# Two attentions joined to the stages around them in one block each: barriers removed, the next stage's first product moved ahead of the last denominators

**Profile.** How to read it: one execution, slowest core, us unless ns; L and a number is a source line. 1 busy time by engine, 2 the same in 40 slices (tenths; PEclk the granted TensorE clock), 3 DMA queues, 4 the chain that set the end, 5 groups by cost and what they waited for, 6 DMA issues and landing times. The chain is left out here.

```text
span 2172.7 us, 49733 instructions
## 1 busy us (share of the span) xinstructions
PE 2043.0 (94%) x21372; PEld 862.2 (40%) x21372; DVE 1556.8 (72%) x1901; ACT 1392.7 (64%) x1660; POOL 359.8 (17%) x354
## 2 busy tenths in 40 slices
PE   8998999799999999999879999999699999999986
PEld 3444444243443443433334545454233333333332
DVE  5565654599898898899945333332389999999967
ACT  3233222799989989899733313131299999999825
POOL 3242332000000000002122121211013410000004
PEclk9999999899999999999979999999899999999988
DMA  5675364628557665586243101030277877778531
GB/s 197 212 273 193 112 178 137 143 56 179 112 117 158 131 133 128 120 179 156 46 120 114 59 20 59 21 83 20 63 158 171 185 167 163 163 168 176 137 126 78
DMA packets 170841, 283.02 MB, mean 130 GB/s; under 512 B 19113, under 2 KB 121969, under 8 KB 158450
## 3 DMA queue, kind: packets, MB, share of 16 engines
q1 hardware_dynamic: 158082, 188.50, 30.7%
q0 software_dynamic: 12528, 91.23, 21.0%
HBM read 116.89 MB, written 71.50 MB: 87 GB/s over the span
## 5 line engine op out<-in xcount | busy, mean ns | idle before, releaser
L1208 ACT ACTIVATE att_pt<-att_sc 128x1024 f32<-128x1024 f32 (+1 forms) x1216 | 1094.5, 1056 | 43.9 <-PE att_sc L1126 14.2
L1251 DVE TENSOR_TENSOR att_acc<-att_acc,att_pt 128x1024 f32<-128x1024 f32 (+2 forms) x752 | 838.7, 1174 | 94.6 <-ACT att_pt L1208 72.2
L1122 PE MATMUL att_sc<-const_shared_q,const_shared_k 97*32 97x512 f16 x4096 | 284.5, 384 | 23.5 <-PEq L548 17.2
L1122 PE MATMUL att_sc<-keys_ctx_q,keys_ctx_k 97*32 97x512 f16 x4096 | 280.9, 380 | 7.3 <-ACT att_pt L1208 7.0
L1140 PE MATMUL att_po<-att_pt,const_shared_v 128*32 128x512 f32 x2048 | 265.0, 593 | 0.0
L1140 PE MATMUL att_po<-att_pt,keys_ctx_v 128*32 128x512 f32 x2048 | 264.9, 593 | 0.0
L1220 POOL DMA_DIRECT2D att_pt<-att_pt x87 | 75.6, 869 | 1028.6 <-PE att_po L1140 1028.6
L1122 PEld LDWEIGHTS att_sc<-const_shared_q,const_shared_k 97*32 97x32 f16 x4096 | 98.7, 96 | 262.8 <-issue 133.7
L1122 PEld LDWEIGHTS att_sc<-keys_ctx_q,keys_ctx_k 97*32 97x32 f16 x4096 | 99.0, 95 | 242.9 <-issue 119.0
L1251 DVE TENSOR_TENSOR att_acc<-att_pt 128x1024 f32<-128x1024 f32 (+1 forms) x96 | 108.8, 1174 | 29.1 <-ACT att_pt L1208 25.8
L1790 DVE TENSOR_TENSOR ffn_htl<-ffn_h,ffn_hth 128x512 f16<-128x512 f32 x64 | 47.6, 748 | 97.1 <-POOL ffn_hth L1719 97.1
(11 more groups left out here) (291 smaller groups left out, 2885.8 us busy)
## 6 DMA issues: line engine op xcount, KB each, us to landing
att_pt<-att_pt POOLq DMA_DIRECT2D x87, 1024.0 KB, 8.2
VC<-ctx_v SPq DMA_DIRECT2D x16, 1024.0 KB, 4.5
KH<-ctx_kh SPq DMA_DIRECT2D x16, 512.0 KB, 3.0
KL<-ctx_kl SPq DMA_DIRECT2D x16, 512.0 KB, 4.1
const_xa<-in_x_dram SPq DMA_DIRECT2D x8, 1024.0 KB, 7.3
const_shared_v<-VC SPq DMA_DIRECT2D x8, 1024.0 KB, 8.3
keys_ctx_v<-VC SPq DMA_DIRECT2D x8, 1024.0 KB, 9.0
const_shared_k<-KH SPq DMA_DIRECT2D x16, 384.0 KB, 10.7
```

The lines of the kernel that those rows point to most:

```text
L1122: mm = pe.matmul(sc[keys, 2 * (u % SLOTS) + h, cut:CH], seg.k[0:SK, kt // TT, head, kt % TT * P + band * D:kt % TT * P + (band + 1) * D], ...
L1208: act.activation(exps(i)[:, 2 * pair:2 * pair + 2, cut:CH], sc[:, 2 * (u % SLOTS):2 * (u % SLOTS) + 2, cut:CH], ACT.Exp, scale=EXP_SCALE). ...
L1251: dve.tensor_tensor(a[:, heads, cut:CH], other[:, heads, cut:CH], p[:, heads, cut:CH], ALU.add).then_inc(add_done, 1)
```

**Timings so far.**

| | us |
|---|---|
| median of 3 runs | 2169.79 |
| lowest, highest | 2168.64, 2171.61 |
| the profiled execution, its own time | 2175.53 |
| the profiled execution, its span | 2172.7 |
| TensorE busy in it | 2043.0 (94%) |
| VectorE busy | 1556.8 (72%) |
| ScalarE busy | 1392.7 (64%) |
| mean granted TensorE clock | 0.975 of full speed |

**Computes.**

```python
x = x + xattn0(layernorm(x), ctx)      # causal self-attention + attention to the context, summed, then @ Wp + bp
x = x + ffn0(layernorm(x))             # (gelu(x @ W1[7] + b1[7]) @ W2[7] + b2[7]) * softmax(x @ Wr.T)[:, 7]
x = x + xattn1(layernorm(x), ctx)      # attention to the context, then @ Wo + bo
x = x + quantised(x)                   # round(x / sx) @ round(rhs / sr) * sx * sr, scales = absmax / 127
```

**Patch.** The exact shifts and the attention behind them now share a block with the stage that follows the attention, in both layers, so no barrier stands between these three; the one between the token projection and the first exact shifts stays. What the barrier guarded is now waited for one by one: `last_output` (VectorE has written the last output) and `all_stored` (the stores of it have landed). The semaphores are cleared by GpSimd in parts, while other engines work. The first group of the next stage's first product is issued on TensorE ahead of the last denominators. In layer 0 the first tokens come during the attention into the memory of the shared values (`load_tokens`), and the bias bp is added to them by accumulating DMAs (`add_bias`), where before they were loaded behind the barrier and GpSimd added the bias. The low part of the output shares memory with `y_self`, with a wait for the store before `y_self` is written again. The loads of the router's weights and of the biases are started at `last_output`; bp and weight piece 2 come behind them, where they came ahead. On VectorE the split of weight piece 1 now comes behind the first layer norm.

```diff
@@ -107,20 +107,31 @@
         handle = self.nc.alloc_semaphore(f"{self.name}_{name}")
-        self.used.append(handle)
+        self.used.append((self.name, handle))
...
-def clear_semaphores(nc):
-    with nc.Block() as block:
-        @block.gpsimd
-        def _(pool):
-            nc.clear_and_free_semaphores(Stage.used)
-    Stage.used.clear()
+class Over:
+    def __init__(self, y_done, outputs, stored, denominators):
+        self.y_done, self.outputs, self.stored, self.denominators = y_done, outputs, stored, denominators
+    def last_output(self, eng):
+        eng.wait_ge(self.y_done, self.outputs)
+    def all_stored(self, eng):
+        for sem, value in self.stored:
+            eng.wait_ge(sem, value)
+def region(nc, block):
+    return nullcontext(block) if block else nc.Block()
@@ -504,6 +515,7 @@
             pe.transpose(self.turned[:], self.most[:], self.const["ident"][:]).then_inc(self.turned_done, 1)
+        pe.wait_ge(self.reloaded, 16 * len(self.first_units))
@@ -540,12 +552,12 @@
-def exact_shifts(nc, name, const, scr, sets):
+def exact_shifts(nc, name, const, scr, sets, block=None, spent=()):
...
         parts = [ExactShifts(s, const, scr, f"set{k}", *x) for k, x in enumerate(sets)]
-        with nc.Block() as block:
+        with region(nc, block) as block:
@@ -558,6 +570,8 @@
             def _(pool):
+                if spent:
+                    nc.clear_and_free_semaphores(spent)
@@ -928,7 +942,7 @@
-def attention(nc, name, const, scr, units, loaded, slots, depth, pairs, pairs_last, spare=(), product=None, io=None, opening=None, lent=None):
+def attention(nc, name, const, scr, units, loaded, slots, depth, pairs, pairs_last, spare=(), product=None, io=None, opening=None, lent=None, block=None, spent=()):
@@ -1002,7 +1016,7 @@
         yh = lent[1][:].bitcast(F16).rearrange("p (k n) -> p k n", n=CH) if lent else s.sb("yh", [P, slots, CH], F16)
-        yl = s.sb("yl", [P, slots, CH], F16)
+        yl = y_self.bitcast(F16).rearrange("p k (a n) -> p k a n", a=2)[:, :, 0, :] if lent else s.sb("yl", [P, slots, CH], F16)
@@ -1044,11 +1058,13 @@
+        over = Over(y_done, outs(NC - 1), [(sem, 32 * len(range(k, stores(len(units) - 1), len(stored)))) for k, sem in enumerate(stored)], None)
...
-        with nc.Block() as block:
+        with region(nc, block) as block:
@@ -1077,6 +1093,10 @@
+                def load_tokens(w):
+                    wait_alone(sp, s.sp_passed, pv_done, ends[w])
+                    opening.load_tokens(sp, io)
@@ -1094,12 +1114,9 @@
                     work.append((ends[w] + LAG_LOADED, load_opening, w))
+                    work.append((ends[-2] + LAG_LOADED, load_tokens, len(units) - 2))
...
                     do(w)
-                if opening:
-                    sp.wait_ge(opening.rest_loaded, 16 * opening.REST)
-                for k, sem in enumerate(stored):
-                    sp.wait_ge(sem, 32 * len(range(k, stores(len(units) - 1), len(stored))))
@@ -1183,7 +1200,7 @@
                     values(i)
-                rest()
+                over.denominators = rest
@@ -1224,6 +1243,8 @@
                             pieces += 1
+                if opening:
+                    opening.add_bias(pool, io)
@@ -1271,6 +1292,9 @@
                     dve.wait_ge(o_copied, c + 1)
+                    v = outs(c) // QC
+                    if lent and not unit(c).final and v:
+                        dve.wait_ge(stored[(v - 1) % len(stored)], 32 * ((v - 1) // len(stored) + 1))
@@ -1451,17 +1476,20 @@
-                load_x(0)
-                sp.dma_start(bp[:], row_of(io["L0_xattn_bp"])).then_inc(p_loaded, 16)
...
                 sp.sem_inc(y_loaded, 32)
-                load_piece(2)
+                sp.sem_inc(x_loaded, 16)
+                ended.last_output(sp)
...
                 sp.dma_start(b2[:], row_of(io["L0_ffn_b2"][eid])).then_inc(b_loaded, 16)
+                ended.all_stored(sp)
+                sp.dma_start(bp[:], row_of(io["L0_xattn_bp"])).then_inc(p_loaded, 16)
+                sp.wait_ge(free["y"], nth("y", -1, TT - 1))
+                load_piece(2)
@@ -1512,7 +1540,7 @@
                     if k == "y":
-                        if j == 0:
+                        if j == 0 and i >= 0:
@@ -1593,8 +1621,12 @@
+                pe.wait_ge(opening.wl_done, opening.PIECES)
+                pe.wait_ge(opening.rest_loaded, 16 * opening.REST)
...
                     group(-1, "y", j, True, alone=True)
+                    if j == 0:
+                        ended.denominators()
@@ -1694,6 +1726,8 @@
                 act.sem_inc(wh_done, 1)
+                ended.last_output(act)
+                act.wait_ge(opening.rest_loaded, 16 * opening.REST)
@@ -1734,10 +1768,14 @@
+                ended.last_output(pool)
...
                 pool.wait_ge(p_loaded, 16)
-                add_bias(0)
-                over_turns(pool, turn, squares)
+                turn(0, True, False)
+                nc.clear_and_free_semaphores(spent)
+                for i in range(1, NX):
+                    turn(i, False, i == NX - 1)
+                squares(NX)
@@ -1766,8 +1804,14 @@
                         dve.wait_ge(done["y"], nth("y", i, j))
-                        dve.wait_ge(xb_done, nth("y", i, j))
-                        dve.scalar_tensor_tensor(out=xa[:, j, :], in0=bank, scalar=1.0 / WS, in1=xa[:, j, :], op0=ALU.mult, op1=ALU.add).then_inc(free["y"], 1)
+                        if i >= 0:
+                            dve.wait_ge(xb_done, nth("y", i, j) - TT)
+                        elif j == 0:
+                            dve.wait_ge(opening.x_ready, 16 * TT)
+                        elif j == 2:
+                            ended.all_stored(dve)
+                        rest = (xa if i >= 0 else opening.x0)[:, j, :]
+                        dve.scalar_tensor_tensor(out=xa[:, j, :], in0=bank, scalar=1.0 / WS, in1=rest, op0=ALU.mult, op1=ALU.add).then_inc(free["y"], 1)
@@ -1877,10 +1921,11 @@
                 dve.sem_inc(wl_done, 1)
-                split(1)
+                ended.last_output(dve)
...
                 norm_of(xa, 0)
+                split(1)
@@ -1899,7 +1944,9 @@
         self.ya = [k[:, n] for n in range(2)]
+        self.x0 = v[:].rearrange("p (t a) c -> p t (a c)", t=TT)
         self.w_loaded, self.rest_loaded, self.ws_done, self.wh_done, self.wl_done = s.sems("w_loaded rest_loaded ws_done wh_done wl_done")
+        self.x_loaded, self.x_ready = s.sems("x_loaded x_ready")
@@ -1909,6 +1956,15 @@
+    def load_tokens(self, sp, io):
+        sp.wait_ge(self.wl_done, self.PIECES)
+        sp.dma_start(self.x0, io["x"].rearrange("b t c -> (b t) c").rearrange("(n t p) c -> n p t c", t=TT, p=P)[0]).then_inc(self.x_loaded, 16)
+    def add_bias(self, pool, io):
+        pool.wait_ge(self.x_loaded, 16)
+        for t in range(TT):
+            pool.dma_start(out=self.x0[:, t, :], in_=row_of(io["L0_xattn_bp"]), accum_op=ALU.add).then_inc(self.x_ready, 16)
@@ -1978,16 +2034,16 @@
         top_r, scale_r, inv_r = (s.sb(n, [P, CT], F32) for n in ("top_r", "scale_r", "inv_r"))
-        pre_x = pre.x0
-        x = [pre_x] + [s.sb(f"x{c}", [P, TT, C], F32) for c in range(1, NX)]
+        top, inv, back = (s.sb(n, [P, TT], F32) for n in ("top", "inv", "back"))
+        scale = s.sb("scale", [P, 2, TT], F32)
+        layer_norm_buffers(s)
...
         ya = [pre.ya, [s.sb(f"ya{n}", [P, CT, CH], F16) for n in "hl"]]
-        top, inv, back = (s.sb(n, [P, TT], F32) for n in ("top", "inv", "back"))
-        scale = s.sb("scale", [P, 2, TT], F32)
-        layer_norm_buffers(s)
+        pre_x = pre.x0
+        x = [pre_x] + [s.sb(f"x{c}", [P, TT, C], F32) for c in range(1, NX)]
@@ -2048,6 +2105,8 @@
                         mm.then_inc(y_done, 1)
+                        if c == 0 and j == 0:
+                            ended.denominators()
@@ -2318,20 +2377,25 @@
                 project_tokens(nc, io, scr, const, segments, first_units, start, bp)
-            exact_shifts(nc, "exa0", const, scr, [(T, own, True, 0, [first_units[1]]), (TC, ctx0, False, 1, [first_units[0]])])
-            attention(nc, "att0", const, scr, [(seg, n) for k, n in enumerate(order) for seg in (segments[k % 2], segments[2])], [segments[0], segments[2]], 2, 5, ((2, 3), (7, 8), (12, 13)), ((2, 3), (6, 7)),
-                      io=io, opening=Opening(s, memory), lent=(xa, bp))
-        clear_semaphores(nc)
+            joint = ExitStack()
+            block = joint.enter_context(nc.Block())
+            exact_shifts(nc, "exa0", const, scr, [(T, own, True, 0, [first_units[1]]), (TC, ctx0, False, 1, [first_units[0]])], block)
+            spent = [sem for name, sem in Stage.used if name in ("ctx", "start", "tok")]
+            opening = Opening(s, memory)
+            over = attention(nc, "att0", const, scr, [(seg, n) for k, n in enumerate(order) for seg in (segments[k % 2], segments[2])], [segments[0], segments[2]], 2, 5, ((2, 3), (7, 8), (12, 13)), ((2, 3), (6, 7)),
```

(22 more changed lines are left out.)

**Forecast.** TensorE was taken to bound most slices, but where the change acts, the chain across a stage's end, with TensorE idle. Gains of 3 + 7 + 6 = 16 us gave 2154 us, range 2146 to 2163.

**Outcome.** Change in run time: -1.2%.

The changed kernel takes 2144.57 us (median of 4 runs, 2139.0 to 2148.2), beside 2169.22 us (2166.73 to 2171.61) for the kernel before: ratio 0.9879, 95% interval [0.9862, 0.9896], 24.65 us less.

A forecast was written before the change was run, and what follows sets the result against it.

The forecast's parts named there:

- The shifts' barriers: At the two starts of attention behind the exact shifts: 1.5 us for each barrier removed, 3 us in all.
- The first attention's end: First attention into feed-forward: small loads land by about 1103.5 against 1111.35, 8 us left, 7 us after the clock deduction.
- TensorE's clock: At the first attention's end: 1 us taken off the gain for TensorE's clock after its new idle time.
- The second attention's end: Second attention into quantised product: first residual 6.3 us earlier, later residuals keep most of it, 6 us gained.
- The feared stall: Waiting for stores before y_self is written stalls VectorE over 2.5 us in each of seven later context units; time 2175 us.

**Why the prediction had the direction right and the size too small.**

The forecast was 16 us less, as 3 us for the exact shifts, 7 for the first attention's end and 6 for the second's; 24.65 us less were measured. Their main cause: at the ends of the two attentions, engines no longer stand idle behind a barrier for data that can be there already. Timed apart, each way round, the end of the first attention is worth 9 to 13 us (the kernel with only the shifts joined took 5.0 us less than the kernel before, with this end joined as well 18.0 us less), the end of the second 8 to 12 us (16.9 us less with the shifts and this end), and the two barriers between exact shifts and attention 5.0 us. Taken away from the whole, 26 us by the same measure, the two ends are 9 and 8 us; added, 13 and 12. Each figure for an end is uncertain by some 3 to 5 us, so where a step failed is read from the traces. The term that was mis-sized most is that of the first attention's end.

- **The shifts' barriers, forecast as 3 us** (1.5 us for each, an estimate that no row stood behind). Right in kind, perhaps somewhat small: 5.0 us (3.0 to 6.9) timed alone; 1.6 and 2.8 us in the traces. The rest of the two waits of TensorE, 9.1 and 3.8 us, is the tail of the stage ahead, whose barrier stayed, as was forecast.

- **The first attention's end, forecast as 7 us. This step failed, and by most.** It held that the scaled bias (bq, which the copies of the turned tokens wait for), could come only 15.8 us after the last output, because SyncE needed 11.7 us to issue the small loads, 8.73 of them for the router's four. That was read off a queue that had 1 MB of tokens, bp and a 1 MB weight piece ahead of these loads. With the tokens already there and the weight piece behind, the four took 2.74 us, and the whole series 5.6 (1086.07 to 1091.65); the last of these loads had landed 10.1 us after the last output (1094.75), and the bias was scaled 11.2 us after it. The proof that the queue did it: with the tokens' load put ahead of them again the four took 6.07 us, and in the kernel before, barriers and all, 2.59 us once they stood first. So the bias came 4.6 us ahead of the forecast, of the 7.9 by which the stretch from the last denominators' product to the router's first product (35.2 us before, 20.3 after) beat it (14.9 us less against 7). Another 1.8 us came behind the scaled bias, because TensorE had turned the tokens by then (from the bias to the router's product 5.4 us before, 3.6 after). 0.6 us lay ahead of the last output, where the denominators' product ran faster, and 1 us is what had been taken off for the clock. In the timed runs less of this shows, 9 to 13 us.

  And the small loads were not the last link of the chain in either trace. Before, the last of them landed at 1110.6, and the bias was scaled at 1111.35 without any idle time before it, since VectorE was busy with the layer norm until 1111.4; ScalarE's copies then waited for TensorE, not for the bias. After, VectorE ended the layer norm at 1093.7, the loads had landed at 1094.75, and it was busy until 1095.9 with the split of weight piece 1 (2.28 us), which the change had put between the norm and the bias. ScalarE waited 4.47 us for the bias there, so some 1 us of the 11.2 is the split's.

- **TensorE's clock, forecast as a loss of 1 us there.** No loss against the kernel before shows, and ahead of the last output there was a gain. Each row below is one stretch: start and end, its length, the busy us (and number of instructions) of TensorE, its weight loads, VectorE, ScalarE and GpSimd, then the granted clock, the DMA share and GB/s. Before (from the last values' product to the last output, from there to the router's first products; then the same for the second attention, where the last stretch ends behind the fourth residual):

```profile
1077.50:1087.71 10.21, 1.75 (x12) 0.16 (x8) 8.80 (x16) 0.60 (x1) 0.00 (x0) 0.71 0.00 0
1087.71:1117.00 29.29, 16.97 (x74) 8.78 (x74) 13.48 (x26) 6.99 (x9) 5.45 (x5) 0.67 0.58 145
2061.00:2070.43 9.43, 1.91 (x8) 0.18 (x8) 7.85 (x12) 0.48 (x1) 0.00 (x0) 0.71 0.00 0
2070.43:2090.00 19.57, 15.88 (x60) 5.56 (x61) 11.33 (x18) 1.28 (x1) 0.00 (x0) 0.79 0.63 242
```

  and after:

```profile
1075.00:1084.68 9.68, 8.36 (x48) 3.33 (x42) 8.89 (x17) 0.60 (x1) 0.00 (x0) 1.00 0.00 0
1084.68:1101.00 16.32, 8.34 (x81) 5.92 (x80) 12.91 (x26) 7.02 (x9) 0.52 (x1) 0.87 0.78 194
2038.10:2047.06 8.96, 8.17 (x43) 2.71 (x40) 8.20 (x13) 1.88 (x2) 0.00 (x0) 1.00 0.00 0
2047.06:2060.00 12.94, 10.44 (x40) 3.82 (x40) 12.43 (x25) 0.21 (x1) 0.00 (x0) 0.87 0.82 301
```

  Before, TensorE worked for 1.75 us of the 10.21 ahead of the last output, and the granted clock was 0.71; after, with the product that was moved ahead, it is busy for 8.36 of 9.68 us, and the clock is 1.00. So the denominators' eight matmuls took 1.06 us instead of 1.70 (1.07 instead of 1.91 at the second end), and the twelve products of the feed-forward's first group 0.38 us each instead of 0.63 (in both kernels the later ones took 0.38). 0.63 against 0.38 are the two levels, 1.2 and 2.4 GHz. The Trainium skill, "TensorE: Matmul & The Clock Gate", section "What's actually happening", calls the slow level the default that activity lifts; these rows agree. Behind the first end's idle time the low clock did come, but no more than before: TensorE waited 5.7 us for the layer norm and then turned the tokens at a granted clock of 0.50, as it had before behind a wait of 4.6 us. At the second end TensorE now waits 2.5 us for a stored output, and the products behind that wait took up to 0.63 us each.

- **The second attention's end, forecast as 6 us.** The mechanism was right: the first residual was expected 6.3 us earlier against the last output and came 6.7 us earlier (9.2 to 2.5 us). What was mis-sized is what comes with it. The forecast let the later residuals lose a little of the lead; they gained, since TensorE was no longer behind: the first to the fourth residual took 7.8 us (2049.6 to 2057.4) instead of 9.6 (2079.6 to 2089.3), and the stage from the first residual on 90.8 instead of 93.1 us. With 0.8 us in front of the last output, that makes 9.8 us in the traces; 8 to 12 us were timed.

- **The feared stall did not come.** The wait for the stores before y_self is written again was to cost 2.5 us in each of seven units. From the first scores to the last denominators the first attention took 690.9 us instead of 689.3, where seven such stalls would be 17.5 us, and the changed kernel with only the barrier at the second attention's end put back, which has the same wait, ran from the first scores to the last masked scores in 681.3 us, less than the kernel before (683.7).

- **What the early tokens are worth apart from the barriers.** With all barriers away but tokens and bias loaded behind the last output, the kernel took 20.9 us less than the kernel before, where the changed kernel takes 26 us less by the same measure (from the ratio); in its trace the scaled bias came 20.1 us after the last output, against 23.6 before and 11.2 with early tokens. Taking the barrier away was not enough: what was waited for next was the load behind it (the first residual came 9.5 us after the last output, 0.3 us with early tokens). With the bias added by accumulating DMAs after the late load it was worse still, 9.6 us less than the kernel before. The Trainium skill, "DMA: Bandwidth & Descriptors", section "Rules for kernel authors", advises to issue a DMA early and wait for it late; here the early issue is worth 5.4 us in the timed runs, uncertain by some 5 us, and 8.9 us in the traces.

**What to carry to other kernels.**

A barrier's price is not the 2 or 3 us that it cost where little could start ahead of it (two between shifts and attention, 5.0 us) but all that could have started ahead of it, 8 to 13 us at each attention's end: list for each engine what it does first behind the barrier, and what data that needs, and load that data ahead. Put work that is ready into the hole in which TensorE waits for the last sums; it pays twice, by its own time and by the clock. When a chain of DMA issues bounds a stage, ask what stands ahead in the queue before taking its issue time over into a sum. And before naming a late instruction as what is waited for, look whether its engine was idle ahead of it: where it was busy, the wait is for that engine's own work.

**What the runs showed of the hardware that was not expected.**

The same four loads of the router's weights (4 KB each, elements of 4 bytes one by one) took, from the start of the first issue to the end of the fourth on SyncE's queue, 2.59 us with nothing outstanding, 2.74 us behind two stores of 256 KB, 4.87 us behind 1 MB and 256 KB with a pause of 1.67 us between them, 6.07 us directly behind 1 MB, and 8.73 us behind 1 MB, 256 KB and 1 MB. In each of the three slow cases the issue of the four ended 0.15 to 0.5 us after the last large load ahead of them had landed (1090.7 and 1090.4, 1092.3 and 1091.8, 1102.95 and 1102.8). So for these loads SyncE itself was held up until what stood ahead in its queue had landed. Loads of whole rows were not held up: behind the same 1 MB of tokens, bp and the weight piece were issued in 0.50 and 0.37 us in the kernel before. What makes the difference is not shown. The Trainium skill, "DMA: Bandwidth & Descriptors", section "Rules for kernel authors", says that such an access is lowered to one descriptor per element; no run here loads the same weights as whole rows, so what that alone costs stays open; the runs show that their issue took up to 6 us longer with large loads ahead.
